# Keys of the second attention, formed per key head in the layout of the score products

### What does this kernel compute?

```python
HIDDEN, NUM_HEADS, NUM_KV = 256, 16, 4
HEAD_DIM, GROUPS = 16, 4
q = x @ Wq + bq
k = x @ Wk + bk                      # 64 features: 4 key heads of 16
v = x @ Wv + bv
q = q.reshape(B, N, NUM_HEADS, HEAD_DIM).transpose(0, 2, 1, 3)
q = q.reshape(B, NUM_KV, GROUPS, N, HEAD_DIM).transpose(0, 2, 1, 3, 4)
k = k.reshape(B, N, NUM_KV, HEAD_DIM).transpose(0, 2, 1, 3)
v = v.reshape(B, N, NUM_KV, HEAD_DIM).transpose(0, 2, 1, 3)
scores = jnp.einsum('bghnd,bhsd->bghns', q, k)
attn = jax.nn.softmax(scores / SCALE, axis=-1)   # SCALE = 4
out = jnp.einsum('bghns,bhsd->bghnd', attn, v)
...
return out @ Wo + bo

# the block behind it (of the previous sequence in the kernel's loop)
hidden = x @ W1 + b1
hidden = hidden + quantum_phase * w_imag * sin(theta + hidden * 0.1) * 0.1
return relu(hidden) @ W2 + b2
```

### Which lines change?

The key projection becomes four steps, one for each key head, placed after the second half's `x2` transposes. Its weights `w_k3` hold the head's 16 columns three times and 16 columns of zeros, so that the product has the rows of the stack already; the two halves of the positions go to the column tiles 0 to 63 and 64 to 127 of one PSUM bank. ScalarE writes all 128 rows with the bias to `k_stack`, and VectorE replaces the 16 rows of each half that hold the low part. Behind the 48 rows of each half the weights are zero and the bias is 1.0, so the rows of ones that `s` needs come out of the same write. The store to scratch memory, the six reads, their waits and ScalarE's wait are gone. The maxima begin two entries earlier among the feed-forward's steps, and 11 small loads are added ahead of the loop.

```diff
--- before.py
+++ after.py
@@ -27,7 +27,7 @@
 NU = 2 * KV
 SLOTS = 6
 WIDE = 3
-MX_START = 4
+MX_START = 2
 KROWS = 3 * HD
 KSTACK = KROWS + 2
 LN_EPS = 1e-5
@@ -107,7 +107,8 @@
                 o.extend(("mix", 1, j) for j in range(4))
     o.append(("nb", 1, 7))
     for h in range(2):
-        o.append(("pk", h))
+        if h:
+            o.extend(("pk", g) for g in range(KV))
         o.extend(("pq", h, m) for m in range(KD))
         if h == 0:
             o.extend(("x2", 1, k) for k in range(KD))
@@ -383,6 +384,7 @@
         w_ffn = sb("w_ffn", [P, 3, KD, D])
         w_q1 = sb("w_q1", [P, KD, D])
         w_vk1 = sb("w_vk1", [P, KD, 2 * KV * HD])
+        w_k3 = sb("w_k3", [P, KD, KV, 64])
         w_o1 = sb("w_o1", [P, KD, D])
         w_f1 = sb("w_f1", [P, KD, NF * P])
         w_f2 = sb("w_f2", [P, NF, D])
@@ -396,7 +398,7 @@
         b2_row = sb("b2_row", [P, D])
         bv_row = sb("bv_row", [P, KV * HD])
         cols = sb("cols", [P, 64])
-        bq, bk = cols[:, 0:2], cols[0:64, 2:3]
+        bq, bk = cols[:, 0:2], cols[:, 56:56 + KV]
         mu, om = cols[:, 4:8], cols[:, 8:12]
         f_b1, f_turn, f_coef = cols[:, 16:24], cols[:, 24:32], cols[:, 32:40]
         minus_half, ln_eps = cols[:, 40:41], cols[:, 41:42]
@@ -577,7 +579,14 @@
             load(b2_row[:], A["b2"].partition_broadcast(P))
             load(bv_row[:], A["bv"].partition_broadcast(P))
             load(cols[:, 0:2], A["bq"].rearrange("(k p) -> p k", p=P))
-            load(cols[0:64, 2:3], A["bk"].rearrange("(k p) -> p k", p=64))
+            sp.wait_ge(c_pool, 2)
+            for r in range(2):
+                for i in range(3):
+                    row = 64 * r + HD * i
+                    load(bk[row:row + HD, :], A["bk"].rearrange("(g d) -> d g", d=HD))
+            for i in range(3):
+                for kd in range(KD):
+                    load(w_k3[:, kd, :, HD * i:HD * i + HD], A["Wk"][kd * P:(kd + 1) * P].rearrange("p (g d) -> p g d", g=KV))
             load(cols[:, 4:6], A["mu_r"].rearrange("(k p) -> p k", p=P))
             load(cols[:, 6:8], A["mu_k"].rearrange("(k p) -> p k", p=P))
             load(f_b1, A["b1"].rearrange("(k p) -> p k", p=P))
@@ -608,24 +617,13 @@
 
                         h = key[1]
                         cut = slice(h * HALF, (h + 1) * HALF)
-                        sp.wait_ge(S["parts"], at(b, "parts", 3 * h + 1))
-                        sp.dma_start(k_dram[:, :, cut].rearrange("i p n -> p i n"), k_parts[:, :, cut].bitcast(F32)).then_inc(S["k_out"], 16)
-                        sp.wait_ge(S["k_out"], at(b, "k_out", 16 * (h + 1)))
-                        for i, part in enumerate((0, 0, 1)):
-                            row = 64 * h + HD * i
-                            sp.dma_start(k_stack[row:row + HD, :, :].bitcast(F32),
-                                         k_dram[part, :, cut].rearrange("(k d) n -> d k n", d=HD)).then_inc(S["ks"], 16)
-                        if h == 1:
-                            fill_queries(b, 1)
-                        sp.wait_ge(S["parts"], at(b, "parts", 3 * (h + 1)))
+                        sp.wait_ge(S["parts"], at(b, "parts", KD * (h + 1)))
                         for i in range(2):
                             sp.dma_start(q_dram[i, :, cut].rearrange("(m p) n -> p m n", p=P), q_parts[:, i, :, cut].bitcast(F32)).then_inc(S["q_out"], 16)
                         if h == 0:
                             sp.wait_ge(S["q_out"], at(b, "q_out", 32))
-                            fill_queries(b, 0)
-                        else:
-                            fill_queries(b, 2)
-                            fill_queries(b, 3)
+                        for u in range(2 * h, 2 * h + 2):
+                            fill_queries(b, u)
                     elif key == ("s", 0, 0, 0):
 
                         if b.part == "loop":
@@ -839,9 +839,9 @@
                         (src,) = full(act, b, key)
                         a(q_parts[:, 0, m, h * HALF:(h + 1) * HALF], src, ACT.Identity, bias=bq[:, m:m + 1]).then_inc(S["part1"], 1)
                     elif k == "pk":
-                        h = key[1]
+                        g = key[1]
                         (src,) = full(act, b, key)
-                        a(k_parts[:, 0, h * HALF:(h + 1) * HALF], src[0:64, :], ACT.Identity, bias=bk).then_inc(S["part1"], 1)
+                        a(k_stack[:, g, :], src, ACT.Identity, bias=bk[:, g:g + 1]).then_inc(S["k_high"], 1)
                     elif k == "mt":
                         u = key[1]
                         (src,) = full(act, b, key)
@@ -867,9 +867,6 @@
                         if k == "h":
                             f = key[2]
                             (src,) = full(act, b, key)
-                            if i == 0 and b.part == "loop":
-
-                                act.wait_ge(S["k_out"], at(b, "k_out", 32))
                             if i >= 2:
                                 act.wait_ge(S["fr"], at(b, "fr", i - 1))
 
@@ -1049,18 +1046,21 @@
                         v.tensor_tensor(prod[:, t % 2, :], sig[:, t % 2, :], src[:, D:2 * D], ALU.mult).then_inc(S["rv_mul"], 1)
                         dve.wait_ge(S["rv_mul"], at(b, "rv_mul", n + 1))
                         norm_stats(b, 8 + n, prod[:, t % 2, :], xs[:, n, :], key)
-                    elif k in ("pq", "pk"):
-
-                        i = 3 * key[1] + (1 + key[2] if k == "pq" else 0)
+                    elif k == "pq":
+                        _, h, m = key
                         (src,) = full(dve, b, key)
-                        h = key[1]
-                        cut = slice(h * HALF, (h + 1) * HALF)
-                        if k == "pq":
-                            bias, parts = bq[:, key[2]:key[2] + 1], [q_parts[:, j, key[2], cut] for j in range(2)]
-                        else:
-                            src, bias, parts = src[0:64], bk, [k_parts[:, j, cut] for j in range(2)]
-                        dve.wait_ge(S["part1"], at(b, "part1", i + 1))
-                        v.scalar_tensor_tensor(parts[1], src, bias, parts[0].bitcast(F32), ALU.add, ALU.subtract).then_inc(S["parts"], 1)
+                        high, low = [q_parts[:, j, m, h * HALF:(h + 1) * HALF] for j in range(2)]
+                        dve.wait_ge(S["part1"], at(b, "part1", KD * h + m + 1))
+                        v.scalar_tensor_tensor(low, src, bq[:, m:m + 1], high.bitcast(F32), ALU.add, ALU.subtract).then_inc(S["parts"], 1)
+                    elif k == "pk":
+
+                        g = key[1]
+                        (src,) = full(dve, b, key)
+                        dve.wait_ge(S["k_high"], at(b, "k_high", g + 1))
+                        for r in range(2):
+                            rows = slice(64 * r + 2 * HD, 64 * r + 3 * HD)
+                            v.scalar_tensor_tensor(k_stack[rows, g, :], src[rows, :], bk[rows, g:g + 1], k_stack[rows, g, :].bitcast(F32),
+                                                   ALU.add, ALU.subtract).then_inc(S["keys"], 1)
                     elif k == "pv":
                         h = key[1]
                         (src,) = full(dve, b, key)
@@ -1317,16 +1317,23 @@
                         product(o[:, D:2 * D], [(k_act[:, kd, ts], w_ffn[:, 2, kd, :]) for kd in range(KD)]).then_inc(fills(key), 1)
                     elif k == "pq":
                         _, h, m = key
+                        if m == 0:
+                            pe.wait_ge(S["x2"], at(b, "x2", 2 * h + 2))
                         take(pe, b, key)
                         product(bank[plan[key][0][0]],
                                 [(w_q1[:, kd, m * P:(m + 1) * P], x2T[:, kd, h * HALF:(h + 1) * HALF]) for kd in range(KD)])\
                             .then_inc(fills(key), 1)
                     elif k == "pk":
-                        h = key[1]
-                        pe.wait_ge(S["x2"], at(b, "x2", 2 * h + 2))
-                        take(pe, b, key)
-                        product(bank[plan[key][0][0]][0:64, :],
-                                [(w_vk1[:, kd, 64:128], x2T[:, kd, h * HALF:(h + 1) * HALF]) for kd in range(KD)]).then_inc(fills(key), 1)
+
+                        g = key[1]
+                        if g == 0:
+                            pe.wait_ge(S["x2"], at(b, "x2", 4))
+                        take(pe, b, key)
+                        for kd in range(KD):
+                            for r in range(2):
+                                last = mm(bank[plan[key][0][0]][64 * r:64 * r + 64, :], w_k3[:, kd, g, :],
+                                          x2T[:, kd, r * HALF:(r + 1) * HALF], start=(kd == 0), stop=(kd == KD - 1))
+                        last.then_inc(fills(key), 1)
                     elif k == "pv":
                         h = key[1]
                         take(pe, b, key)
@@ -1340,8 +1347,8 @@
                         h, t = n // TT, n % TT
                         slot = u % SLOTS
                         if n == 0:
```

(30 more changed lines are left out.)

### What did one profiled run look like?

How to read it: one execution, slowest core, us unless ns; L and a number is a source line. 1 busy time by engine, 2 the same in 40 slices (tenths; PEclk the granted TensorE clock), 3 DMA queues, 4 the chain that set the end, 5 groups by cost and what they waited for, 6 DMA issues and landing times.

```text
span 7205.9 us, 118818 instructions
## 1 busy us (share of the span) xinstructions
PE 6470.8 (90%) x35232; PEld 3554.9 (49%) x35232; DVE 4831.6 (67%) x9707; ACT 3682.8 (51%) x4871; POOL 1214.2 (17%) x1824
## 2 busy tenths in 40 slices
PE   7798898989989899898998989999898998989988
PEld 5255363543636436364463644536345363453734
DVE  5757668576675766757667576675766757667575
ACT  3453735537355363544635446464464644646456
POOL 1013021120201202012030120302202021120212
PEclk9799999999999999999999999999999999999999
DMA  1301111021110201103011030110301103011030
GB/s 44 56 7 41 26 36 30 8 50 19 37 25 8 52 17 37 25 8 57 13 38 25 8 57 12 38 25 8 61 8 37 25 7 61 8 38 28 14 52 7
DMA packets 153088, 207.98 MB, mean 29 GB/s; under 512 B 31217, under 2 KB 75249, under 8 KB 152433
## 3 DMA queue, kind: packets, MB, share of 16 engines
q1 hardware_dynamic: 152432, 199.78, 14.9%
HBM read 136.76 MB, written 58.72 MB: 27 GB/s over the span
## 4 chain that ended last, share of the span: by engine, by line
PE 47%; issue 31%; DVE 9%; POOL 9%; ACT 2%; SPq 1%; DMA 1%; DVEq 1%; POOLq 0%; ACTq 0%
PE banks L1176 14%; PE bank L1383 10%; PE bank L1351 7%; DVE neg L1087 5%; PE banks L1371 4%; POOL r L736 4%; PE bank L1176 3%; PE bank L1289 2%; POOL ln_s L720 2%; PE banks L1187 2%; PE bank L1287 1%; PE bank L1187 1%; POOL xs L725 1%; POOL xf L730 1%; ACT r L856 1%
## 5 line engine op out<-in xcount | busy, mean ns | idle before, releaser
L856 ACT ACTIVATE r<-banks 128x1024 f32<-128x1024 f32 x2048 | 2006.3, 1024 | 609.1 <-PE banks L1371 607.8
L1087 DVE TENSOR_REDUCE neg<-bank 128x1 f32<-128x512 f32 x2560 | 1647.3, 686 | 490.7 <-PE bank L1351 487.6
L1383 PE MATMUL bank<-r,v_aug 128*32 128x512 f32 x8192 | 1108.7, 615 | 10.1 <-ACT r L856 10.1
L1079 DVE TENSOR_REDUCE neg<-bank 128x1 f32<-128x1024 f32 x768 | 914.0, 1219 | 233.6 <-PE bank L1351 229.7
L718 POOL TENSOR_TENSOR ln_s<-ln_s,cols 128x1 f32<-128x1 f32 x512 | 131.1, 256 | 3759.6 <-DVE ln_s L956 3759.6
L1402 PE MATMUL banks<-r_a,w_f 128*128 128x512 f32 x1024 | 609.7, 692 | 42.8 <-DVE r L1134 42.3
L1415 PE MATMUL banks<-w_f,r 128*128 128x256 f32 x2048 | 514.1, 393 | 19.8 <-ACT r L773 12.1
L736 POOL TENSOR_TENSOR r<-r 128x512 f32<-128x512 f32 x256 | 325.7, 1272 | 841.2 <-DVE r L1125 841.2
L876 ACT ACTIVATE r<-banks,cols 128x512 f32<-128x512 f32 x256 | 173.8, 685 | 552.8 <-PE banks L1402 460.9
L1351 PE MATMUL bank<-k_stack,q_first 48*128 48x512 f32 x1024 | 268.0, 528 | 183.9 <-DMA k_stack<-k_scratch 130.2
L1415 PEld LDWEIGHTS banks<-w_f,r 128*128 128x128 f32 x2048 | 367.3, 190 | 128.3 <-issue 56.2
(11 more groups left out here) (169 smaller groups left out, 11200.3 us busy)
## 6 DMA issues: line engine op xcount, KB each, us to landing
q_scratch<-q_parts SPq DMA_DIRECT2D x64, 512.0 KB, 6.3
q_first<-q_scratch SPq DMA_DIRECT2D x192, 128.0 KB, 4.4
q_second<-q_scratch SPq DMA_DIRECT2D x192, 128.0 KB, 5.4
q_own<-q_scratch SPq DMA_DIRECT2D x192, 128.0 KB, 9.9
q_late<-q_scratch SPq DMA_DIRECT2D x192, 128.0 KB, 6.5
xs<-x SPq DMA_DIRECT2D x64, 256.0 KB, 2.7
out<-xf SPq DMA_DIRECT2D x32, 512.0 KB, 3.0
k_stack<-k_scratch SPq DMA_DIRECT2D x96, 128.0 KB, 3.7
```

The costliest lines, as they stand in the source:

```text
L856: a(probs[:, 4 * (c % 2) + h, :], ps03[:, lo:lo + 2, :].rearrange("p a n -> p (a n)"), ACT.Exp, scale=1.0 / HD ** 0.5).then_inc(S["p"], 1)
L1079: last = v.tensor_reduce(neg[:, u % 2, n:n + 1], ps47[:, lo:lo + 2, :].rearrange("p a n -> p (a n)"), AX.X, ALU.max, negate=True).then_inc ...
L1087: v.tensor_reduce(neg2[:, n, r:r + 1], src, AX.X, ALU.max, negate=True).then_inc(S["mx"], 1)
L1383: last = mm(bank[7][32 * h:32 * h + 32, :], v_aug[:, TT * r + c, u % KV, :], probs[:, 4 * (c % 2) + h, r * HALF:(r + 1) * HALF], start=(c ...
```

### How long did it take before?

| | |
|---|---|
| median time | 7241.78 us (7220.04 to 7246.55, 3 runs) |
| profiled execution, its own time | 7207.94 us |
| span of the profiled execution | 7205.9 us |
| TensorE busy (PE) | 6470.8 us, 90% |
| VectorE busy (DVE) | 4831.6 us, 67% |
| ScalarE busy (ACT) | 3682.8 us, 51% |
| GpSimd busy (POOL) | 1214.2 us, 17% |
| mean granted TensorE clock | 0.968 of full speed |
| chain that ended last | PE 47%, issue 31%, DVE 9%, POOL 9% |
| TensorE idle before line 1351 until k_stack had landed | 144.1 us, 17 times |

### Faster or slower?

New time over old: 0.9901, so faster.

| | before | after |
|---|---|---|
| median time | 7234.0 us (7216.05 to 7246.55, 6 runs) | 7158.73 us (7139.9 to 7173.16, 6 runs) |
| profiled execution, span | 7205.9 us | 7152.3 us |
| TensorE busy | 6470.8 us, 90% | 6524.7 us, 91% |
| VectorE busy | 4831.6 us, 67% | 4913.2 us, 69% |
| moved by DMA | 207.98 MB | 187.41 MB |

The ratio of the times is 0.9901, 95% interval 0.9885 to 0.9917: the change makes the kernel faster by 1.0%, 75 us by the medians. (Before ran again beside after, so its median differs a little from the one in the table ahead.)

The account below looks back on a forecast made before the run. The prediction took TensorE's 8.31 us wait ahead of the first maxima as the cost, with VectorE's reduce of 1.2 us a maximum pacing the stretch after. Sum: 7241.8 - 88 + 12 = 7166 us, range 7105 to 7222 us.

Parts of the forecast that it names:

- The wait ends, the queries are in time: Ahead of the first maxima: TensorE's 8.31 us wait goes, and the first unit's queries arrive in time through an earlier store.
- The key steps at about 7.7 us, two column tiles at once: Added on TensorE: four key steps of 8 instructions, 1.8 to 2.2 us each, replacing the second half's 1.93 us.
- The forecast's way to lose: Key steps: column tile pairs do not overlap, 13.8 us instead of 7.7, a turn gains about -0.5 us, kernel 7262 us.
- The first half's key products only filled a wait: Ahead of the transpose: the first half's key products fell into the layer norm wait, where they only filled time.
- First maximum 4.4 us earlier: Start of the maxima: VectorE gets its first one about 4.4 us earlier, as they come two entries earlier.
- 5.5 us a turn: Each loop turn: 2.5 us less TensorE idle, earlier first maximum, 0 to 2.5 us from the clock; taken as 5.5 us.
- Loads, 12 us: Ahead of the loop: 11 more small loads, about 1.09 us of queue each, delay everything once by 12 us.
- The first turn like the others: Loop turns: the same 5.5 us gain was counted for all 16, the first included.
- the turns' term: Whole loop: 16 turns at 5.5 us each, 88 us gained.
- the loads' term: Ahead of the loop: 12 us added once for 11 more small loads.

### Why was the prediction right, and where its steps missed?

The time was forecast as 7166 us, within 7105 to 7222, and measured as 7158.73 us. The main cause is the one that it named: in every turn TensorE stood idle 7.8 us ahead of the first row maxima, until keys that had gone through scratch memory were back, and in the changed kernel it doesn't wait. What shows it: when nothing but the order of the transfers was changed in the kernel before, the wait shrank to 2.6 us and the time fell to 7162.27 us, as far as with the change. The changed kernel removes the whole wait, but pays for it with products: its key steps take 7.09 us of TensorE, where 1.93 us stood at that place, and doubling them cost 110.5 us, 6.9 us a turn. Both kernels end at nearly the same time because the first maximum comes 5.3 us earlier in one, which keeps 2.6 us of the wait, and 4.9 us in the other, which adds 5.2 us of work to a removed 7.8 and begins the maxima 1.8 us sooner.

Point by point:

- **The wait ends, the queries are in time.** Right. `q_first` is issued 14 us ahead of its use, and no turn has idle time ahead of the first maxima.
- **The key steps at about 7.7 us, two column tiles at once.** Right, 7.09 us: 7.09 / 32 = 0.222 us a recorded product, against 3.70 / 8 = 0.46 us for the full width of the query projection. The forecast's way to lose (pairs that do not overlap, 13.8 us, from 0.43 us a product, where its own row gives 1.93 / 4 = 0.48) would have shown as the 13.95 us that the doubled products took, and the kernel with them took 7269.22 us, slower than before. "TensorE: Matmul & The Clock Gate" of the Trainium skill, section "Measured speedup vs the span model", gives 2.38 times for three column tiles of 32. The rows here give 0.46 / 0.222 = 2.1 times for two tiles of 64; no run has three.
- **The first half's key products only filled a wait.** Right. The idle time ahead of the transposes went from 0.50 to 2.56 us, and the transposes wait for the same layer norm.
- **First maximum 4.4 us earlier.** Right, 4.9 us. 1.8 us of it come from beginning the maxima two entries earlier, 2.6 from the wait of 7.8 less the 5.2 of added products. Of the other 0.5, 0.4 is that the steps between the bias addition and the second half's key products take 5.43 us (3679.63 to 3685.06) where they took 5.85 (3712.24 to 3718.09).
- **5.5 us a turn, since the gain at the start counts in full and the clock adds up to 2.5 us.** Too much: the traces show 3.4 us. Of the 4.9 us won ahead of the first maximum, 2.0 are given back while the maxima and the feed-forward run together (97.0 to 99.1 us). The step that missed is the clock: the forecast took it to stay up once the wait is gone, and it falls later instead. TensorE ran at half clock for 12.7 us a turn of that stretch in the changed kernel, for 11.0 before. Little of the 2.0 us can be the work alone: in the two turns of the changed kernel whose clock stayed up the stretch took 94.6 us, and in the quickest turns of before, at half clock for 4.1 us right behind the wait, 94.8. The products moved between the maxima cost 0.3 us (94.3 to 94.6 us at full clock, without and with the earlier start). The rest of the 2.0 us comes in turns whose clock falls; how it divides between the clock and element work that ScalarE and VectorE had done during the wait stays open. Filling the wait didn't keep the clock up either: with products in the wait of the kernel before, the granted clock around it rose from 0.75 to 1.00, fell later in the stretch, and the time stayed (0.999, 0.9975 to 1.0005).
- **Loads, 12 us.** Too much. The start grew by 5.2 to 6.0 us, since the twelve loads that replace one took 9.1 us in the queue, 0.76 each instead of 1.09, and a later one took 0.58 instead of 2.96.
- **The first turn like the others.** It wasn't: it gained 10.2 us, with TensorE idle for 13.8 us ahead of its first maxima before and not at all after. No feed-forward of a previous sequence runs in it.

So the mechanism was right, and that the sum came so close, 76 us forecast and 75.3 measured, is in part luck: by the traces it is 53.6 us, the turns' term being a third smaller (58.8 instead of 88 us) and the loads' term half. The 22 us between traces and timed runs go with the granted clock: the profiled execution of before had 0.968 where its timed runs had 0.964 in the median, and it took 25 us less than their median. That of the changed kernel had 0.973 to their 0.972. Why one execution gets more of the clock than another no run shows.

### What carries over to other kernels?

When an engine waits for a transfer, read the queue that issued it before the layout is blamed: a store that is ready 8 us before it is issued stands behind someone else's wait, and reordering a few lines of the issuing engine can bring what a new data path brings. A path without memory isn't free either: here it replaced 7.8 us of idle time by 5.2 us of products on the engine that the first maxima wait for. Where both are to be had, count the products that the direct layout adds against the wait that a better order would leave (2.6 us here). And compare stretches of equal work at an equal clock before a difference of a microsecond is put down to the work: here 1.0 of 1.3 us went with the clock.

### What did the runs show of the hardware?

The granted clock falls in the busy stretch too, not only behind a long wait, and there it does cost. Two turns of the changed kernel, the stretch of the maxima with the feed-forward (windows: stretch, its length, busy us and instructions of PE, PEld, DVE, ACT and POOL, the granted clock, DMA share and GB/s):

```profile
3265.04:3359.65 94.61, 83.78 (x287) 40.58 (x285) 83.40 (x123) 36.28 (x54) 28.45 (x33) 1.00 0.13 25
3702.56:3804.53 101.97, 92.47 (x287) 43.19 (x285) 83.83 (x123) 36.05 (x54) 28.46 (x33) 0.90 0.12 26
```

The same work, VectorE busy for the same 83 us, and 7.4 us longer at a clock of 0.90 instead of 1.00; the clock is at one of two levels, 1.2 or 2.4 GHz, so 0.90 is a fifth of the stretch at the lower one. A turn can fall on either kind, in before (94.8 to 99.2 us, missing clock times its length 2.1 to 8.6 us) as in after (94.6 to 102.0, 0.0 to 10.2 us). TensorE and VectorE hand tiles to one another here, and TensorE is idle for short times between them. "TensorE: Matmul & The Clock Gate" of the Trainium skill, section "HAM oscillation — how this bites in real kernels", tells of work behind each wait for a DMA that starts at the low clock. The trace of before agrees (0.77 in the 25 us behind the wait, products of 2.07 us for 1.13), but keeping TensorE busy through the wait gave no time back. In the 25 us behind it VectorE was busy for 23.1 us at either clock, and the clock fell again in the stretch itself, where missing clock times length came to 5.5 us a turn in the mean, with products in the wait and without. The kernel with the key products doubled repeats the price: the stretch took 94.5 to 94.6 us in the seven turns whose clock stayed up, and 101.9 us in one that had 10.2 us of missing clock.
